# Eight expert tiles taken from the lists of the first four chunks, run while the last chunk is projected, normed, routed and ranked

## The edit

The tiles are 8 + 24 of 256 rows and 8 of 128. The first eight are full tiles from the lists as they stand after the first four chunks; their table is built on VectorE right behind the last scan, and a second table for the other 32 follows when the last chunk is ranked. The last chunk's steps are placed between the steps of tiles 0 to 3 on each engine. The fillers ahead of the experts go, except two. The product `yp` has one PSUM buffer for two, the pads behind the lists are 128 rows long for 768 and are written ahead of tile 7, and buffers that both stages need are allocated outside the scan's. Core of the diff (indentation of moved code left out):

```diff
-PAIRS, SINGLES = 32, 8
-NT = PAIRS + SINGLES
+FIRST, PAIRS, SINGLES = 8, 24, 8
+REST = PAIRS + SINGLES
+NT = FIRST + REST
+FIRST_CHUNKS = NCH // 2
...
             def pad_list(eng, e):
-                eng.dma_start(lists[bass.ds(end, CH + TS), :]...
+            eng.dma_start(lists[bass.ds(end, P), :], pad[:, 0, :]).then_inc(padded, 16)
...
 sync:
                 store_residual(NCH - 2)
+            sp.wait_ge(table_ready, 1)
+            sp.wait_ge(stored, 16 * (NCH - 1))
+            for k in range(2):
+                sp.wait_ge(scattered[k], 16 * 2 * TPC * (FIRST_CHUNKS // 2))
+            for j in range(4):
+                load_rows(j)
+                load_weights(j)
+            store_residual(NCH - 1)
+            for j in range(4, NT):
+                if j == FIRST - 1:
                 sp.wait_ge(count_ready, 1)
                 for e in range(E):
                     pad_list(sp, e)
-                store_residual(NCH - 1)
+                if j == FIRST:
+                    sp.wait_ge(table_ready, 2)
+                    sp.wait_ge(stored, 16 * NCH)
+                    sp.wait_ge(padded, 16 * (E + 1))
+                    for k in range(2):
+                        sp.wait_ge(scattered[k], 16 * 2 * TPC * BATCH)
...
 gpsimd:
                 layer_norm_power(pool, post_norm, NCH - 1)
-                pool.wait_ge(padded, 16 * (E + 1))
+            for j in range(NT):
+                if j == 2:
                 pool.wait_ge(slots_ready, NCH + 1)
                 for k in range(2 * TPC):
                     scatter(NCH - 1, k)
+                (the output scatters of tile j)
...
 scalar:
+            move(0)
+            move(1)
+            for j in range(NT):
+                silu(j)
+                if j == 0:
                 post_norm_rows(NCH - 1)
+                if j == 1:
+                    post_norm_out(NCH - 1, 0)
                 add_residual(NCH - 1)
-                post_norm_out(NCH - 1)
+                    post_norm_out(NCH - 1, 1)
+                if j == 2:
+                    nc.scalar.preload_act_table_set(EXP_LN)
                 router_exp(NCH - 1)
                 nc.scalar.preload_act_table_set(SILU)
+                if j + 2 < NT:
+                    move(j + 2)
...
 tensor:
                 spin(2, ident[:, :])
-                for pair in range(TPC // 2):
-                    project_out(NCH - 1, pair)
-                spin(6, ident[:, :])
-                post_turn(NCH - 1)
+            turn_rows(0)
+            project_out(NCH - 1, 0)
+            turn_rows(1)
+            project_out(NCH - 1, 1)
+            first_product(0)          # waits for gated, NCH: hp lies where y_ps was
+            for j in range(NT):
+                if j == 1:
+                    post_turn(NCH - 1, 0)
+                if j == 2:
                 route(NCH - 1)
-                spin(3, ident[:, :])
+                if j == 3:
                 rank(NCH - 1)
-                spin(24, ident[:, :])
+                if j + 1 < NT:
+                    first_product(j + 1)
+                if j == 1:
+                    post_turn(NCH - 1, 1)
+                if j + 2 < NT:
+                    turn_rows(j + 2)
+                second_product(j)     # waits for y_gated of tile j - 1, before: j - 2
...
 vector:
+            first_table()             # from run[:, FIRST_CHUNKS * TPC, :], 13 steps up to table_ready
+            gate(NCH - 1)
+            for pair in range(TPC // 2):
+                add_out(NCH - 1, pair)
+            post_norm_first(NCH - 1)
+            dve.wait_ge(residual_added, NCH - 1)
+            post_norm_shift(NCH - 1)
+            for j in range(NT):
+                if j == 2:
+                    router_max(NCH - 1)
+                    choose(NCH - 1)
+                if j == 3:
+                    find_slots(NCH - 1)
+                    rest_table()
+                weigh_rows(j)
```

More of the change, by code:

```diff
@@ L216, in normed_rows @@
             return [h_all[:, bass.ds(c * TPC + i, 1), :].rearrange("p a d -> p (a d)") for i in range(TPC)]
+        w_out_sb = sb("w_out_sb", [P, MT, D], F32)
+        sp_one = sb("sp_one", [P, MT, CH], F32)
+        before = sb("before", [P, P], F32)
+        ones = sb("ones", [P, P], F32)
+        router_a = sb("router_a", [P, E], F32)
+        router_b = sb("router_b", [DH, E], F32)
+        expert_no = sb("expert_no", [P, E], F32)
+        list_start = sb("list_start", [P, E], F32)
+        token_no = sb("token_no", [P, GT], I32)
+        row = sb("row", [P, 2, TPC, ROW], F32)
+        xm_a = sb("xm_a", [P, CH], F32)
+        xm_b = sb("xm_b", [DH, CH], F32)
+        col = sb("col", [P, 4, TPC], F32)
+        prob = sb("prob", [P, 3, TPC, E], F32)
+        top = sb("top", [P, TPC, 8], F32)
+        top_i = sb("top_i", [P, TPC, 8], U32)
+        pick = sb("pick", [P, 3, TPC, E], F32)
+        place = sb("place", [P, TPC, E], F32)
+        placed = sb("placed", [P, 2, TPC, E], F32)
+        slot_f = sb("slot_f", [P, 2, TPC], F32)
+        slot = sb("slot", [P, 2, 2, TPC], U32)
+        tile_no = sb("tile_no", [P, REST], F32)
+        single_no = sb("single_no", [P, SINGLES], F32)
+        single_start = sb("single_start", [P, E], F32)
+        single_end = sb("single_end", [P, E], F32)
+        single_e = sb("single_e", [P, SINGLES], F32)
+        single_row = sb("single_row", [P, SINGLES], F32)
+        single_fit = sb("single_fit", [P, SINGLES, E], F32)
+        count = sb("count", [P, E], F32)
+        fills = sb("fills", [P, E, TOK // TS], F32)
+        tiles_of = sb("tiles_of", [P, E], F32)
+        tile_end = sb("tile_end", [P, E], F32)
+        fit = sb("fit", [P, REST, E], F32)
+        row_f = sb("row_f", [P, REST], F32)
+        idle = sb("idle", [P, REST], F32)
+        run = sb("run", [P, GT + 1, E], F32)
+        begin = sb("begin", [P, E])
+        taken = sb("taken", [P, E])
+        rest_start = sb("rest_start", [P, E])
+        yg = sp_one
+        work0 = ps("work0", [P, CH])
         with ExitStack() as mctx:
@@ L246, in mamba_moe @@
             hc = sb("hc", [P, HS, MT, CH], F32, mctx)
+            gres = sb("gres", [P, 2, MT, CH], F32, mctx)
             h_last = sb("h_last", [P, MT, N], F32, mctx)
[L248 to L286, removed]
             b_bc = ps("b_bc", [P, CH], mctx)
@@ L296, in mamba_moe @@
             y_ps = ps("y_ps", [P, MT, CH], mctx)
+            work1 = ps("work1", [P, CH], mctx)
+            work = [work0, work1]
             filled = [sem(f"work_filled{k}") for k in range(2)]
@@ new lines, in mamba_moe @@
+        xt_in = [sem(f"xt_in{k}") for k in range(4)]
+        w1_in = [sem(f"w1_in{k}") for k in range(4)]
+        w2_in = [sem(f"w2_in{k}") for k in range(4)]
+        turned = sem("turned")
+        xt_moved = sem("xt_moved")
+        hid_filled = sem("hid_filled")
+        hid_silu = sem("hid_silu")
+        y_filled = sem("y_filled")
+        share_done = sem("share_done")
+        gate_done = sem("gate_done")
+        y_gated = sem("y_gated")
+        y_sent = sem("y_sent")
+        token_kept = sem("token_kept")
@@ new lines, in mamba_moe, with width, turned_piece @@
+        PARTS = 3
+        EVERY = PAIRS // SINGLES + 1
+        entry = list(range(FIRST)) + [FIRST + (PAIRS + j // EVERY if j % EVERY == EVERY - 1 else j - j // EVERY)
+                                      for j in range(REST)]
+        blocks = [1 if e >= FIRST + PAIRS else TT for e in entry]
+        blocks_to = [sum(blocks[:j]) for j in range(NT + 1)]
+        def width(j):
+            return blocks[j] * P
+        def turned_piece(c):
+            return tr[:, c // 2, c % 2 * TS:(c % 2 + 1) * TS]
@@ new lines, in mamba_moe, with pad_list, _, spread_c @@
+        block = ctx.enter_context(nc.Block())
+        def pad_list(eng, e):
+            end = eng.value_load(count_i[0:1, e:e + 1], min_val=e * LIST, max_val=e * LIST + TOK)
+            eng.dma_start(lists[bass.ds(end, P), :], pad[:, 0, :]).then_inc(padded, 16)
+        @block.sync
+        def _(sp):
+            sp.dma_start(ids_sb[:, :], ids).then_inc(ids_in, 16)
+            for dst, src in ((vec[:, :], c128), (ident[:, :], ident_d), (sel[:, :, :], sel_d),
+                             (w_in_a[:, :], w_in[0:P, :]), (w_in_b[:, :], w_in[P:D, :]),
+                             (w_x_sb[:, :, :], w_x.rearrange("(m p) r -> p m r", p=P)),
+                             (w_dt_sb[:, :], w_dt), (before[:, :], before_d),
+                             (router_a[:, :], router_w[0:P, :]), (router_b[:, :], router_w[P:D, :]),
+                             (w_out_sb[:, :, :], w_out.rearrange("(m p) r -> p m r", p=P))):
+                sp.dma_start(dst, src).then_inc(weights_in, 16)
+            def spread_c(c, first=False):
+                s = c % 2
+                k, uses = pre_use(c, "XP")
+                sp.wait_ge(freed[k], uses + 2)
+                sp.dma_start(c_scratch[s], c_rows[:, :]).then_inc(c_stored, 16)
+                sp.wait_ge(c_stored, 16 * c + 16)
```

(282 more changed lines are left out.)

1778 lines of the change are left out of this document (750 added, 1028 removed).

## The computation

```python
h = onehot(x) @ W                                   # (4, 1024, 192)
h = h + mamba(layernorm(h))                         # d_inner 384, 16 states
# mamba: xin, res = split(layernorm(x) * w + b @ in_proj); xin = silu(conv4(xin))
#        h_t = exp(delta * A) * h_(t-1) + delta * B * xin;  y = C . h_t + xin * D
#        return (y * silu(res)) @ out_proj
t = layernorm(layernorm(h)) * gamma + beta          # 4096 tokens
probs = softmax(t @ router_w)                       # 8 experts
topw, topi = top_k(probs, 2);  topw /= sum(topw)
y = sum over the two experts e of topw[e] * (silu(t @ w1[e]) @ w2[e])   # d_ff 768
out = h + y
```

## Where the time went without the edit

| | |
|---|---|
| median of 3 runs | 1261.57 us (1257.73 to 1262.25) |
| profiled execution, its own time | 1261.28 us |
| its span in the trace | 1259.5 us |
| TensorE busy | 1121.9 us (89%) |
| VectorE busy | 842.8 us (67%) |
| GpSimd busy | 703.4 us (56%) |
| ScalarE busy | 654.9 us (52%) |
| mean granted clock of TensorE | 0.941 |

### Profiler output for the unedited kernel

How to read it: one execution, slowest core, us unless ns; L and a number is a source line. 1 busy time by engine, 2 the same in 40 slices (tenths; PEclk the granted TensorE clock), 3 DMA queues, 4 the chain that set the end, 5 groups by cost and what they waited for, 6 DMA issues and landing times. The chain is left out here.

```text
span 1259.5 us, 14328 instructions
## 1 busy us (share of the span) xinstructions
PE 1121.9 (89%) x4536; PEld 646.9 (51%) x4536; DVE 842.8 (67%) x1285; ACT 654.9 (52%) x1112; POOL 703.4 (56%) x347
## 2 busy tenths in 40 slices
PE   9898889889889899889889977777999999999995
PEld 3342334334434334335334333334478898889885
DVE  5578899999999989999999999993301111111011
ACT  3646637746846946856765764441034444344441
POOL 6654656667777667777666766765213333332333
PEclk9988889999999989999998987888899999999998
DMA  2110311321231141141141132109377877787772
GB/s 67 49 34 34 96 39 41 78 69 61 75 86 63 39 102 67 50 107 60 47 113 51 53 92 78 60 37 198 108 179 183 204 173 182 184 201 174 190 185 22
DMA packets 97802, 123.67 MB, mean 98 GB/s; under 512 B 9970, under 2 KB 86210, under 8 KB 97728
## 3 DMA queue, kind: packets, MB, share of 16 engines
q1 hardware_dynamic: 80736, 98.19, 27.9%
q0 software_dynamic: 16992, 24.58, 10.4%
HBM read 92.87 MB, written 21.98 MB: 91 GB/s over the span
## 5 line engine op out<-in xcount | busy, mean ns | idle before, releaser
L487 POOL TENSOR_TENSOR hc<-hst,c_bc 128x1536 f32<-128x1536 f32 x128 | 443.0, 3461 | 240.2 <-DVE hst L1241 240.0
L942 PE MATMUL y_ps<-hc,ident 128*128 128x512 f32 x768 | 393.4, 652 | 5.7 <-POOL hc L487 5.7
L942 PEld LDWEIGHTS y_ps<-hc,ident 128*128 128x128 f32 x768 | 153.2, 207 | 193.4 <-issue 183.5
L1538 POOL DMA_INDIRECT out<-ys,token x72 | 111.0, 1542 | 238.9 <-DVE ys L1662 114.8
L696 ACT ACTIVATE decay_ps<-delta,a_neg 128x512 f32<-128x512 f32 x256 | 170.0, 683 | 113.0 <-DVE hst L1241 112.6
L1256 DVE TENSOR_TENSOR dbu<-du,b_bc 128x1536 f32<-128x1536 f32 x128 | 221.3, 1729 | 9.9 <-PE b_bc L926 9.8
L1662 DVE TENSOR_SCALAR ys<-yp,gate_c 128x192 f32<-128x192 f32 x72 | 27.2, 414 | 296.2 <-PE yp L1628 296.2
L1555 ACT ACTIVATE xp<-tr,affine 128x256 f32<-128x256 f32 (+3 forms) x160 | 77.5, 536 | 210.3 <-PE tr L1593 209.8
L1611 PE MATMUL hp<-xp,w_sb 64*128 64x256 f32 (+1 forms) x1440 | 152.9, 364 | 13.9 <-ACT hid L1572 9.6
L1241 DVE TENSOR_TENSOR_SCAN hst<-decay_ps,h_last,dbu 128x512 f32<-128x512 f32 x128 | 155.6, 1256 | 0.8 <-ACT decay_ps L696 0.8
L1241 DVE TENSOR_TENSOR_SCAN hst<-decay_ps,dbu 128x512 f32<-128x512 f32 x128 | 148.2, 1199 | 11.3 <-ACT decay_ps L696 11.2
(11 more groups left out here) (187 smaller groups left out, 1135.4 us busy)
## 6 DMA issues: line engine op xcount, KB each, us to landing
c_bc<-c_scratch SPq DMA_DIRECT2D x64, 512.0 KB, 3.6
w_sb<-w SPq DMA_DIRECT2D x40, 576.0 KB, 5.5
w_sb<-w SPq DMA_DIRECT2D x40, 288.0 KB, 4.1
w_sb<-w SPq DMA_DIRECT2D x40, 192.0 KB, 4.0
xt<-lists SPq DMA_DIRECT2D x32, 197.0 KB, 4.9
du<-sp_one POOLq DMA_DIRECT2D x7, 768.0 KB, 8.2
delta<-du POOLq DMA_DIRECT2D x7, 768.0 KB, 5.8
lists<-pad SPq DMA_DIRECT2D x8, 591.0 KB, 11.2
```

Of the source, the lines that this page charges most:

```text
L487: nc.gpsimd.tensor_tensor(hc[:, n % HS, :, :], hst[:, n % 2, :, :], c_bc[:, (n // CG) % 2, n % CG:n % CG + 1, :].broadcast_to([P, MT, CH]) ...
L942: mm = nc.tensor.matmul(y_ps[:, m, :], ident[:, :], hc[:, n % HS, m, :], start=False, stop=(n == N - 1))
L1538: nc.gpsimd.indirect_dma_start(out, bass.IndirectOffsetOnAxis(token[:, j % 4, t:t + 1], 0), ys[:, j % 4, t, :], None, bounds_check=TOK - 1 ...
```

## A guess before measuring

Latency was taken to bound the kernel between last scan and first expert product, TensorE from there on. Terms: 40 - 6 + 2 - 5 = 31 us saved, giving 1231 us, range 1222 to 1244.

## Measured

The kernel now needs 2.7% less time.

| | before | after |
|---|---|---|
| median | 1260.8 us (4 runs) | 1225.82 us (1224.69 to 1227.12, 4 runs) |
| span of the profiled execution | 1259.5 us | 1223.4 us |
| last product of the scan begins on GpSimd | 855.82 us | 855.21 us |
| first expert product begins | 913.84 us | 878.80 us |
| last expert product ends | 1245.85 us | 1211.02 us |

The ratio to the kernel before is 0.9726 (95% interval 0.9704 to 0.9748), 35 us less. The first expert product begins 35.0 us earlier, and the expert stage keeps its length: 332.0 us before, 332.2 us after.

What follows compares the result with a forecast made beforehand.

Steps and rivals of the forecast that it cites:

- The bound: Expert stage, from the first expert product on: TensorE is the bound, busy 231.74 of 240 us, so its start counts.
- The start: Between last scan and first expert product: that product begins at 874 us, 40 us earlier.
- The first table: On VectorE behind the last scan: 13 dependent steps, about 3 us, fitting in 8.13 idle us.
- The added work: TensorE in the expert stage: 4.2 us of router products plus 2 us for turning and ranking the last chunk.
- The removed wait: TensorE in the expert stage: the wait of tile 1 for its move goes, about 2 us.
- The stumbles: 5 us allowed for ScalarE table loads, VectorE ranks and second table, late GpSimd scatters, lower clock without fillers.
- The rival: Tile 8's rows come late, pipeline drains; with held projection about 45 us return, 1275 us; slower by over 0.5%: 0.03.
- The rival's other part: Start of the expert stage: loads of the first tiles, taken in one burst, hold the projection; within the 45 us.

## Looking back

### Why the prediction was right, and where its terms were off

The prediction was 1231 us, 31 us less, from four terms: the first expert product 40 us earlier, 6 us of added TensorE work, 2 us of a removed wait, and 5 us for stumbles. Measured were 1225.82 us, 35 us less. The mechanism was right. Three of the four sizes were off, in both directions, and it is partly luck that the sum came within about 5 us: the start came 5 us later than forecast, and the 5 us set aside for stumbles were not needed behind it.

**The main cause.** Before, TensorE began its first expert product 58.0 us after the last scan product began (913.84 - 855.82), because projection, norm, router, ranks, list scatters and a row load were done one after the other. After the change this time is 23.6 us (878.80 - 855.21), and the stage behind it is as long as before (332.0 and 332.2 us). Two things made this. With the rows and weights of the first four tiles loaded early and all of the last chunk's steps still ahead of the experts, the kernel took 1236.84 us against 1260.15 before. With the steps also placed between the tiles it took 1225.82 us. With both taken out and the rest of the change left in, it took 1257.69 us, ratio 0.9987 (95% interval 0.9971 to 1.0002). So the early loads gave 20.9 us and the interleaving 11.0, each with the fillers that it makes needless.

**The bound.** The step that TensorE bounds the expert stage, so only its start counts, held: it is busy 195.76 of 204 us in the steady part after the change.

**The start: 40 us forecast, 35.0 measured.** The first product was forecast at 874 and came at 878.80. The term was about 5 us too large. Two sizes in it were off, and the low clock behind a wait wasn't in it:
- The first table was put at 3 us, 13 steps at the size of a small one. It took 6.2 us (855.03 to 861.27), since its second step took 3.49 us and not about 0.2: it ran beside GpSimd's last product of the scan (855.21 to 858.62), and both ended together. That put back the row load, which was issued at 862.46 and not at 859, and all loads behind it. Tile 0 was still turned at 865.55, as forecast (865), but by luck: its rows were usable 3.1 us after the issue, and the forecast had 4.9.
- That tile 1's rows queue behind tile 0's weights had been seen, but the prediction gave it no size, and its start term had nothing for the clock. TensorE waited 5.17 us for them, and after that its granted clock was 0.50, so that the turning took 1.51 us for 0.84 and the projection's second half 4.05 us for 2.12, 2.6 us more together. With the two row loads ahead of the weights and nothing else changed the kernel took 1217.37 us, and the first product began 16.6 us behind the last scan product instead of 23.6.

**The added work: 6 us forecast, 3.8 measured.** The router products were priced from rows at a low clock (884.19 - 880.03 = 4.2 us; the granted clock was 0.58 from 878 to 890). Between expert products the clock is 1.00 and the same products take 2.35 us; turning and ranks add 1.4 us.

**The removed wait: 2 us forecast, 2.13 measured, and more found beside it.** Before, behind the start of the first expert product TensorE waited 2.13 us for the move of tile 1, as forecast. Two things of that stretch were in no term: the first product took 5.84 us in part at a low clock, where later ones take 4.16, and the turning of tile 1 (0.7 us) now lies ahead of it. Together 4.5 us went, and 3.8 us of added work came. From the start of the first expert product to that of the last tile's second product it is 325.9 us before (913.84 to 1239.73) and 324.9 after (878.80 to 1203.66).

**The stumbles: 5 us set aside, none found behind the first expert product.** One of those named, the lower clock, came ahead of it and is the 2.6 us counted above. The router, second table, eight scatters and pads beside tiles 2 to 7 cost no wait on TensorE. The rival, that the pipeline drains at tile 8, did not occur: GpSimd issues the last list scatter at 925 to 926 us and tile 8's rows are asked for at 932.48, 10.9 us before they are turned. But the slack was thinner than the five tiles that had been counted on: the pads held the queue for 9.48 us ahead of tile 7, whose rows were asked for 7.3 us before they were turned and take over 5 to land. The rival's other part, that the first loads hold the projection, did occur and cost about 7 of its 45 us.

**The fillers.** A lower clock without them was one of the stumbles. In the kernel before, without its fillers in the tail, the time is 1259.15 us, ratio 0.9994 (0.9977 to 1.0010). They mostly fill a wait for rows. Without them tile 0 is turned 1.7 us sooner, and about 1.1 us of that go to the low clock in the turning and the first product.

### What to carry to other kernels

When one long stage must wait for the last piece of another, ask which of its tiles need only the pieces already done. Here 8 of 40 did, and loading the first of them early, without any interleaving, brought about three fifths of the gain (20.9 of 34.3 us). Then order the first loads by when TensorE asks for them: small operands that gate in-order work ahead of bulk weights. And price work that moves into a busy stage at the clock of that stage, not at the clock of the idle stretch it comes from.

### What the runs showed of the hardware

- A VectorE step with two SBUF inputs, 128x64 f32, took 3.49 us when it began together with a GpSimd multiply that reads SBUF (855.21 us both; they ended at 858.70 and 858.62), and 0.22 us in the same form at 859.60 when GpSimd ran no arithmetic. The kernels that took 1236.84, 1257.69 and 1217.37 us show 3.49 us at this step again. By the Trainium skill, "SBUF — State Buffer", section "Who interferes with whom", a VectorE instruction with two SBUF inputs contends with a GpSimd instruction that reads SBUF, and the port pair they share is an exclusive lock. The trace agrees: the step, 0.22 us long otherwise, ended 0.08 us after the multiply; no run here took the overlap away, so this cause is argued from the trace.
- An idle time of 5.17 us on TensorE was followed by about 6 us at a granted clock of 0.50 (873 to 879), in which 12 matmuls of 128x192 took 4.05 us instead of 2.12. With the rows loaded first no idle time there was over 0.81 us, and the clock stayed at 1.00 (864 to 879). The Trainium skill, "TensorE: Matmul & The Clock Gate", section "What's actually happening", names the idle state 1.2 GHz and the busy one 2.4 GHz; the rows agree.
- A 197 KB row load let TensorE go on 3.1 us after its issue with SyncE's queue empty, and one of the same size 6.2 us after its issue behind 1.15 MB of weights on the same queue.
